# Two attention sums on two engines, low weights of two experts moved, reciprocals in two f16 halves

## The diff under test

For the last two pairs the exponentials are added up in two sums: GpSimd keeps the tiles of SHARED (pair 6: 2, 4, 6, 8, 10, 11; pair 7: 2, 4, 6, 8, 10) in ACC, VectorE adds the others in a buffer of its own (DACC, in the space of Z), and the denominators are the column sums of both, accumulated in one bank. In pair 7 the last tile's values are weighed between the two parts. The low weights of experts 6 and 7 are made by VectorE between the experts, and TensorE waits for them only at these experts. The reciprocals of pairs 0 to 6 are scaled by 4096 and split into two f16 numbers; two f16 products spread them in place of the float32 one, and the division scales back.

```diff
 CHUNKS = [(0, 401), (401, 400), (801, 400), (1201, 400)]
 NCH = len(CHUNKS)
 WSCALE = 256.0
+RSCALE = 4096.0
 KSCALE = 16.0
 CROOT = 0.70710678
 RING = 3
...
         PB = sb("PB", [P, PR, 512], F32)
         OO = sb("OO", [P, 2, TC], F32)
         REC = sb("REC", [P, 2 * 4], F32)
+        RHL = sb("RHL", [P, 2, 4], F16)
         ACC = sb("ACC", [P, 2, 512], F32)
         Z = sb("Z", [P, 2, NT, E], F32)
         FIRST = sb("FIRST", [P, 1], F32)
...
         out_done = sem("out_done")
 
         ADDS = KT - 2
+        SHARED = {L1.iters - 2: (2, 4, 6, 8, 10, 11), L1.iters - 1: (2, 4, 6, 8, 10)}
+        LATE = (NEXP - 2, NEXP - 1)
+        DACC = [Z[:, i].rearrange("p i e -> p (i e)") for i in range(2)]
 
         def chunk_of(l, n, c):
 
...
 
             return l == 1 and AHEAD <= n + 2 < PAIRS
 
-        def adds_before(n, t):
-
-            return ADDS * n + t - 2
+        def halved(l, n):
+            return l == 1 and n < L1.iters - 1
+
+        def pool_tiles(n):
+            return SHARED.get(n, range(2, KT))
+
+        def own_tiles(n):
+            return [t for t in range(2, KT) if t not in pool_tiles(n)]
+
+        def pool_added(n, t):
+            return sum(len(pool_tiles(i)) for i in range(n)) + sum(v <= t for v in pool_tiles(n))
+
+        def own_added(n, t):
+            return sum(len(own_tiles(i)) - 1 for i in SHARED if i < n) + max(1, sum(v <= t for v in own_tiles(n)) - 1)
 
         block = es.enter_context(nc.Block())
 
...
                                             in1=KAB[p][rows, 0, j, c0:c0 + w], op=ALU.subtract).then_inc(kv_lo, 1)
             pool.wait_ge(kv_lo, 2 * NCH * AHEAD)
 
-            for n in range(L1.iters - 1):
-                for t in range(2, KT):
+            for n in range(L1.iters):
+                for t in pool_tiles(n):
                     s = n * KT + t
                     kr = keys(t)
                     pool.wait_ge(exp_done[1], s + 1)
                     if t == 2:
                         pool.wait_ge(acc_begun, n + 1)
                     else:
-                        pool.wait_ge(p_added, adds_before(n, t))
+                        pool.wait_ge(p_added, pool_added(n, t) - 1)
                     nc.gpsimd.tensor_tensor(out=ACC[0:kr, n % 2, :], in0=ACC[0:kr, n % 2, :], in1=PB[0:kr, s % PR, :],
                                             op=ALU.add).then_inc(p_added, 1)
             inverse_root(3)
...
                     bn, bt = divmod(s - PR, KT)
                     if bt < 2:
                         act.wait_ge(acc_begun, bn + 1)
-                    elif bn == L1.iters - 1:
-                        act.wait_ge(d_added, bt - 1)
+                    elif bt in pool_tiles(bn):
+                        act.wait_ge(p_added, pool_added(bn, bt))
                     else:
-                        act.wait_ge(p_added, adds_before(bn, bt) + 1)
+                        act.wait_ge(d_added, own_added(bn, bt))
                 nc.scalar.activation(PB[0:kr, s % PR, :], SBANK[s % 2][0:kr, :], ACT.Exp, scale=L1.scale).then_inc(exp_done[1], 1)
 
             def expert_high(e, i):
...
             def reciprocals(l, n):
                 L = LS[l]
                 dve.wait_ge(den_done[l], n + 1)
-                nc.vector.reciprocal(REC[:, 0:NT * L.heads], EBANK[:, 0:NT * L.heads]).then_inc(rec_done[l], 1)
+                last = nc.vector.reciprocal(REC[:, 0:NT * L.heads], EBANK[:, 0:NT * L.heads])
+                if halved(l, n):
+                    link(last)
+                    link(nc.vector.tensor_scalar(RHL[:, 0, :], REC[:, 0:4], RSCALE, None, ALU.mult))
+                    last = nc.vector.scalar_tensor_tensor(out=RHL[:, 1, :], in0=REC[:, 0:4], scalar=RSCALE, in1=RHL[:, 0, :],
+                                                          op0=ALU.mult, op1=ALU.subtract)
+                last.then_inc(rec_done[l], 1)
 
             def divide(l, n, tile=None):
 
                 at = slice(0, TC) if tile is None else slice(P * tile, P * tile + P)
                 dve.wait_ge(rec_spread[l], n + 1)
                 dve.wait_ge(osb_done[l], n + 1)
-                last = nc.vector.tensor_tensor(OO[:, 1, at], EBANK[:, at], OO[:, 0, at], ALU.mult)
+                last = nc.vector.scalar_tensor_tensor(out=OO[:, 1, at], in0=EBANK[:, at], scalar=1 / RSCALE if halved(l, n) else 1.0,
+                                                      in1=OO[:, 0, at], op0=ALU.mult, op1=ALU.mult)
                 if l == 0:
 
                     link(last)
...
                 nc.vector.scalar_tensor_tensor(out=EW[e][1][:, half], in0=estage[e][:, half], scalar=WSCALE, in1=EW[e][0][:, half],
                                                op0=ALU.mult, op1=ALU.subtract).then_inc(e_low, 1)
 
-            def add_last(t):
-
+            def add_own(n, t):
+
+                first, second = own_tiles(n)[:2]
+                if t == first:
+                    return
                 kr = keys(t)
-                n = L1.iters - 1
                 s = n * KT + t
+                acc = DACC[n % 2]
                 dve.wait_ge(exp_done[1], s + 1)
-                if t == 2:
-                    dve.wait_ge(acc_begun, n + 1)
+                if t == second:
+                    dve.wait_ge(kv_lo, 2 * NCH * AHEAD)
+                    nc.vector.tensor_tensor(acc, PB[:, (n * KT + first) % PR, :], PB[:, s % PR, :], ALU.add).then_inc(d_added, 1)
                 else:
-                    dve.wait_ge(d_added, t - 2)
-                nc.vector.tensor_tensor(ACC[0:kr, n % 2, :], ACC[0:kr, n % 2, :], PB[0:kr, s % PR, :], ALU.add).then_inc(d_added, 1)
+                    dve.wait_ge(d_added, own_added(n, t) - 1)
+                    nc.vector.tensor_tensor(acc[0:kr], acc[0:kr], PB[0:kr, s % PR, :], ALU.add).then_inc(d_added, 1)
 
             def last_heads(l):
                 n = LS[l].iters - 1
...
                         for c in L1.plan[u] if n + 1 < L1.iters else ():
                             chunk_max(n + 1, c)
 
+                        if u == 0 and n - 1 in SHARED:
+                            add_own(n - 1, KT - 1)
                         if n == 0 and u == 1:
                             queries1_low(2)
                         if fills(1, n) and u - 1 in FSLOTS[:1 + NCH]:
...
                                 queries1_low(n + 2)
                             else:
                                 keys1_low(n + 2, step - 1)
-                        if u in split_slots(n)[1]:
+                        if n not in LATE and u in split_slots(n)[1]:
                             expert_low(n, split_slots(n)[1].index(u))
                         if u == 2:
                             begin_sum(n)
-                        if n == L1.iters - 1 and u >= 3:
-                            add_last(u - 1)
+                        if n in SHARED and u - 1 in own_tiles(n):
+                            add_own(n, u - 1)
                         if n and u == L1.den_at:
                             reciprocals(1, n - 1)
                         if n and u == L1.spread_at + 1:
...
                             add_heads(1, n - 1)
                         if u == L1.turn_at - 1 and n + 1 < L1.iters:
                             negate_max(1, n + 1)
-                add_last(KT - 1)
+                add_own(L1.iters - 1, KT - 1)
                 last_heads(1)
 
             dve.wait_ge(identity, 1)
...
                     hidden_low(e + 2)
                 else:
                     add_expert(e)
+                if e < 2 * len(LATE):
+                    expert_low(LATE[e // 2], e % 2)
 
         @block.tensor
         def _(pe):
...
                               start=t == 0, stop=t == KT - 1)
                 last.then_inc(pv_done[1], 1)
 
+            def column_sums(acc, begin, end):
+                for qt in range(NT):
+                    for j in range(2):
+                        at, cols = L1.heads * qt + j, TC * j + P * qt
+                        last = tiled(64, EBANK[:, at:at + 1], acc[:, cols:cols + P], ONES[:, 0:1], start=begin and (end or at == 0),
+                                     stop=end and (begin or at == 2 * NT - 1))
+                return last
+
             def denominators(l, n):
 
                 if n:
...
                         at = L0.heads * qt
                         last = tiled(WIDE0, EBANK[:, at:at + L0.heads], OO[:, 0, P * qt:P * qt + P], SEL[:, 0:P:L0.slot], start=True, stop=True)
                 else:
-                    pe.wait_ge(*((d_added, ADDS) if n == L1.iters - 1 else (p_added, ADDS * (n + 1))))
-                    for qt in range(NT):
-                        for j in range(2):
-                            at, cols = L1.heads * qt + j, TC * j + P * qt
-                            last = tiled(64, EBANK[:, at:at + 1], ACC[:, n % 2, cols:cols + P], ONES[:, 0:1], start=True, stop=True)
+                    pe.wait_ge(p_added, pool_added(n, KT - 1))
+                    last = column_sums(ACC[:, n % 2], True, n not in SHARED)
```

(19 more changed lines are left out.)

## What the kernel has to compute

```python
x = x + tanh(g_xattn[0]) * L0_xattn(layernorm(x), ctx)       # 16 heads of 16, ALiBi
x = x + tanh(g_ffn[0]) * L0_ffn(layernorm(x))                # weights on an fp6 grid

def L1_xattn(query, ctx):
    q, k, v = heads(query @ w_q), heads(ctx @ w_k), heads(ctx @ w_v)   # 16 heads of 64, 1601 keys
    attn = softmax(einsum('bhqd,bhkd->bhqk', q, k) * 64 ** -0.5)
    return merge(einsum('bhqk,bhkd->bhqd', attn, v)) @ w_o
x = x + tanh(g_xattn[1]) * L1_xattn(layernorm(x), ctx)

def L1_ffn(tokens):
    topk_vals, topk_idx = top_k(tokens @ router_w.T, 2)
    weights = softmax(topk_vals)
    h = gelu(einsum('td,edf->etf', tokens, w1))              # 8 experts, 256 -> 512 -> 256
    out = einsum('etf,efd->etd', h, w2)
    return sum(weights[..., None] * gathered(out, topk_idx), axis=1)
x = x + tanh(g_ffn[1]) * L1_ffn(layernorm(x))
```

## The kernel as it stood

| | |
|---|---|
| median of 3 runs | 400.75 us (400.61 to 400.81) |
| the profiled execution's own time | 400.26 us |
| span of its slowest core | 398.4 us (cores: 396.7 to 398.4) |
| mean granted TensorE clock | 0.987 to 0.991 of full speed |
| TensorE busy | 374.1 us (94%) |
| VectorE busy | 299.2 us (75%) |
| ScalarE busy | 241.5 us (61%) |
| GpSimd busy | 169.7 us (43%) |

### One profiled run, no edit

The page is one execution under the profiler, slowest core; times in us unless marked ns, Lnnn a source line. Parts: engine busy times, 40 slices in busy tenths (PEclk is TensorE's granted clock), DMA queues, the critical chain, the costliest instruction groups (busy, mean ns, idle before and its releaser), DMA issues.

```text
span 398.4 us, 12072 instructions; the slowest of 8 cores (396.7 to 398.4 us)
## 1 busy us (share of the span) xinstructions
PE 374.1 (94%) x5162; PEld 275.5 (69%) x5162; DVE 299.2 (75%) x510; ACT 241.5 (61%) x455; POOL 169.7 (43%) x177
## 2 busy tenths in 40 slices
PE   5999999999999988799999999999999989999997
PEld 5555533333345865568888988989888758788886
DVE  8689897979766878879788787887878597547443
ACT  2543478897864447677587576775866583234442
POOL 6286000789004003287765647646377690000000
PEclk9699999999999999999999999999999998999999
DMA  7637534230001013103102131031310700000000
GB/s 174 167 70 155 125 111 123 79 126 21 2 2 44 2 36 112 41 2 107 45 14 96 45 107 44 7 104 44 107 43 4 212 1 2 2 2 2 1 2 28
DMA packets 15902, 23.99 MB, mean 60 GB/s; under 512 B 1995, under 2 KB 11276, under 8 KB 15848
## 3 DMA queue, kind: packets, MB, share of 16 engines
q1 hardware_dynamic: 14600, 22.40, 20.6%
q0 software_dynamic: 832, 0.53, 0.6%
q10 hardware_dynamic: 416, 0.28, 0.4%
HBM read 16.81 MB, written 0.26 MB: 43 GB/s over the span
## 4 chain that ended last, share of the span: by engine, by line
PE 73%; DVE 12%; ACT 6%; POOL 4%; issue 3%; DMA 2%; SPq 0%; POOLq 0%; ACTq 0%; DVEq 0%
PE banks L1226 47%; PE banks L1462 9%; PE banks L1399 5%; POOL ACC L568 4%; ACT PB L682 3%; PE banks L1378 3%; DVE MX L940 3%; PE banks L1353 3%; PE banks L1232 2%; DVE MX L948 2%; DMA U<-ctx_t 2%; PE banks L1491 1%; DVE U L1018 1%; DVE WQ L1018 1%; PE banks L1250 1%
## 5 line engine op out<-in xcount | busy, mean ns | idle before, releaser
L568 POOL TENSOR_TENSOR ACC<-ACC,PB 128x512 f32<-128x512 f32 (+1 forms) x77 | 106.8, 1387 | 59.7 <-DVE ACC L1003 32.1
L940 DVE TENSOR_REDUCE MX<-banks 128x1 f32<-128x400 f32 (+1 forms) x128 | 69.1, 570 | 31.3 <-PE banks L1226 30.7
L698 ACT ACTIVATE PB<-banks 128x512 f32<-128x512 f32 (+1 forms) x104 | 61.1, 594 | 25.7 <-PE banks L1226 24.6
L948 DVE TENSOR_REDUCE MX<-banks 128x2 f32<-128x802 f32 x64 | 61.5, 990 | 10.8 <-PE banks L1353 5.9
L682 ACT ACTIVATE PB<-banks 128x512 f32<-128x512 f32 (+1 forms) x104 | 55.4, 596 | 15.4 <-PE banks L1378 11.7
L1462 PE MATMUL banks<-PB,R 128*64 128x256 f32 (+1 forms) x312 | 42.5, 385 | 0.0
L1226 PE MATMUL banks<-QA,R 128*64 128x256 f16 x312 | 40.7, 277 | 0.8 <-ACT PB L698 0.5
L1226 PE MATMUL banks<-QB,R 128*64 128x256 f16 x312 | 40.7, 276 | 0.0
L1226 PE MATMUL banks<-W1H,CTH 128*64 128x128 f16 (+2 forms) x338 | 37.1, 219 | 0.0
L1226 PE MATMUL banks<-W1L,CTH 128*64 128x128 f16 (+2 forms) x338 | 37.1, 219 | 0.0
L1226 PE MATMUL banks<-W1H,CTL 128*64 128x128 f16 (+2 forms) x338 | 37.1, 219 | 0.0
(11 more groups left out here) (196 smaller groups left out, 816.1 us busy)
## 6 DMA issues: line engine op xcount, KB each, us to landing
S<-w SPq DMA_DIRECT2D x14, 512.0 KB, 5.5
R<-R SPq DMA_DIRECT2D x12, 200.1 KB, 3.1
U<-W1H SPq DMA_DIRECT2D x12, 100.1 KB, 3.5
U<-ctx_t SPq DMA_DIRECT2D x3, 400.0 KB, 9.3
R<-wk SPq DMA_DIRECT2D x2, 512.0 KB, 4.0
R<-wv SPq DMA_DIRECT2D x2, 512.0 KB, 4.0
WQ<-wq SPq DMA_DIRECT2D x2, 512.0 KB, 3.9
WO<-wo SPq DMA_DIRECT2D x2, 512.0 KB, 4.2
```

Of the source, the lines that this page charges most:

```text
L568: nc.gpsimd.tensor_tensor(out=ACC[0:kr, n % 2, :], in0=ACC[0:kr, n % 2, :], in1=PB[0:kr, s % PR, :], op=ALU.add).then_inc(p_added, 1)
L698: nc.scalar.activation(PB[0:kr, s % PR, :], SBANK[s % 2][0:kr, :], ACT.Exp, scale=L1.scale).then_inc(exp_done[1], 1)
L940: nc.vector.tensor_reduce(MX[:, i, qt, ch:ch + 1], MBANK[c % 2][:, 0:w], axis=AX.X, op=ALU.max).then_inc(mx_reduced[1], 1)
L948: nc.vector.tensor_reduce(MX0[:, h, qt, :, ch], BANKS[PLACE0["m", n, k]][:, :, 0:SPAN], axis=AX.X, op=ALU.max).then_inc(mx_reduced[0], 1)
```

## A guess before measuring

The prediction took TensorE as the bound until pair 5 and GpSimd's chain of additions in pair 6, which should become bound by TensorE. Sum: 400.75 - 2.4 - 1.75 + 0.3 + 0.1 = 397.0 us, between 395.8 and 398.6.

## On the chip

The kernel needs nearly the same time, 0.49% more.

| | before | after |
|---|---|---|
| median | 400.78 us | 402.68 us |
| ratio, 95% interval | | 1.0049 (1.0038 to 1.0059) |
| span of the slowest core | 398.4 us | 401.2 us |
| granted clock, pairs 6 and 7 | 0.86 in the 12.57 us behind the gap | 0.69 in 5.45 us behind another gap |

What follows compares the result with a forecast made beforehand.

Steps and rivals of the forecast that it cites:

- Two more small linked operations, in slack, charged 0.1 us: VectorE, each pair: two more small linked operations, perhaps 0.5 us a pair, lie in slack; 0.1 us charged in all.
- Pair 6 becomes bound by TensorE, gaps of 2.4 us go, the clock holds and gives 1.75 us: Pair 6: fewer GpSimd additions remove 2.4 of 2.86 us of TensorE gaps; without the gap the clock holds, 1.75 us.
- The slower side of the forecast: Linked operations delay maxima, all seven pairs lose 0.7 us; gap before pair 7's denominators merely moves: 401.6 us, chance 0.04.
- Its other term: All seven pairs: linked operations delay the maxima that free TensorE's banks, a loss of 0.7 us each.
- The sums and the low weights are worth 2.4 us of gaps and 1.75 us of clock, less 0.3 us: Pair 6 and behind it: gains of 2.4 us in gaps and 1.75 us in clock, up to 0.3 us lost at the end.
- The 0.3 us for a late last addition: Very end: TensorE sums one part early; if GpSimd's last addition comes late, this costs up to 0.3 us.
- The spread is 0.44 us either way: Reciprocals' spread: eight passes of 128 columns before and eight after, 0.44 us either way.
- Low weights beside the experts have room: Beside the experts: VectorE is busy 20.68 of 44.80 us, so 9 us more of low weights have room.

## Afterwards

### Why the prediction was wrong

The forecast was a gain of 3.8 us, from 400.75 to 397.0 us; measured were 402.68 us, 1.9 us slower than before. The main cause: VectorE's scaling of the reciprocals to f16, an operation on 4 columns, waits for the addition that GpSimd is in the middle of. It takes 0.90 us, and TensorE, which needs the result for the spread, gets it late in each of pairs 1 to 5. With the scaling reading from PSUM instead, it took 0.16 us and the kernel 398.72 us, so the wait cost 4.0 us, 0.73 us in each of five pairs and a little more. The f16 spread gives 1.3 us of that back; the net loss by the split into halves is 2.6 us, 0.53 us a pair: with the float32 spread put back, and all else as changed, the kernel took 400.04 us. A second cost of nearly the same size took away most of what the two sums should have given.

1. "Two more small linked operations, in slack, charged 0.1 us": this step failed. The cost that was put at 0.1 us measured 2.6 us net, as the operations were not in slack. The chain at this point is VectorE's queue (maxima, low parts of the keys, begin of the sum, reciprocals), and before the change it arrived just in time: TensorE had no gap there, and that was read as slack. Slack is the time between VectorE's result and TensorE's need of it, and the forecast did not read it: in the kernel before, a middle pair's reciprocals ended at 290.66 us and the spread began at 291.10, so it was 0.44 us. The added duration also came out as 1.1 us a pair (from 293.60 to 294.73 us in the kernel after), not 0.5, because the scaling began inside a GpSimd addition and ended with it. Even 0.5 us would have been more than the slack. Applied to the kernel before alone, the halves made it 403.10 us against 400.74, so nothing else of the change is needed for the loss. With the reciprocals written to PSUM and both halves made from there, the same three operations took 0.16 to 0.19 us each in the middle of a GpSimd addition, and the kernel took 398.72 us. That settles the wait as one for reading from SBUF, not the price of an operation or of a link (the next operation waiting for its end). The Trainium skill, SBUF — State Buffer, section "SBUF: two separate sides", says that VectorE and GpSimd share a pair of ports as an exclusive lock, held for a whole instruction, and that a VectorE operation asks for it in a 2-port mode or with two inputs from SBUF; by that rule the scaling, which reads one float32 tensor from SBUF, waits for the end of the addition if it runs in a 2-port mode. The trace agrees on the wait: 0.90 us, and it ends within 0.03 us of the addition. No run here shows the mode itself.

2. "Pair 6 becomes bound by TensorE, gaps of 2.4 us go, the clock holds and gives 1.75 us": the mechanism was right for GpSimd's chain of additions, but this step failed too, as it did not ask what VectorE's new additions stand in front of. VectorE works in order. Its addition of the exponentials of tile 9 was put ahead of the negation of the next pair's maxima, beside GpSimd it took 1.55 us instead of 0.69, and TensorE waited 1.79 us. The granted clock then averaged 0.69 over 5.45 us, a loss of 1.7 us, where it had averaged 0.86 over 12.57 us (1.75 us) before: the same gap with the same bill, a few tiles earlier. That is the slowest core; behind the same gap the clock fell on four of the eight cores. The slower side of the forecast had named that the gap might merely move, at a chance of 0.04. Its sum, 400.75 + 4.9 - 4.1 = 401.6 us, does not fit its own words, since a gap that merely moves does not give the 4.1 us; without them it comes to 405.7 us. Its other term was 0.7 us in all seven pairs, by late maxima; measured were 0.53 us net in five, by late reciprocals. With only the negation moved ahead of the addition the kernel took 399.94 us, 2.74 us less than the changed one: 1.34 us of gap, and the rest, 1.40 us, fits the clock, whose rows showed 1.00 again on all eight cores.

3. "The sums and the low weights are worth 2.4 us of gaps and 1.75 us of clock, less 0.3 us": the right mechanism once the two waits are gone, and 0.8 us too much. With the float32 spread and the negation moved the kernel took 397.40 us against 400.45, 3.05 us less, where the forecast had 2.4 + 1.75 - 0.3 = 3.85. The 0.3 us for a late last addition was not seen: TensorE had no wait before the last denominators. What the forecast put at nothing is TensorE's own work on the second sum: 16 more column sums in each of pairs 6 and 7. A group of 16 takes 0.44 us, so I estimate 0.9 us for both. Over pairs 6 and 7, from the first products behind pair 6's maxima to the last denominators, TensorE's idle time fell from 3.04 to 0.82 us (2.2 us, forecast 2.4), but its busy time only from 31.69 to 30.76 us, although the clock that held should have taken 1.7 us off it. A gap of 0.45 us ahead of the negated maxima is left; VectorE's second sum stands in that chain too (its addition of tile 7), and whether moving that as well would close it was not tried. A gap of 0.4 us stood at these maxima before the change too.

4. "The spread is 0.44 us either way": wrong, on the good side. The number of products in the trace is the same (8), their pace is not: 0.25 us from the f16 spread to the next product, 0.43 us for the float32 one. Over seven pairs this is 1.34 us (397.40 against 396.06 us), a gain that the changed kernel had in it and did not show, as the wait ahead of the spread was larger.

5. "Low weights beside the experts have room": right. Each took 1.22 us there instead of 2.2 us beside GpSimd, and TensorE's run over the experts stayed at 41.98 us.

All three parts with both waits removed took 396.06 us. The forecast missed because an engine that is 75% busy was taken as one with slack everywhere.

### What to carry to other kernels

Before adding an operation to an engine off the critical path, find the next thing TensorE takes from that engine and read how long it lay ready: here it was 0.44 us, and operations of 1.1 us put in front of it made TensorE 0.74 us late. Beside GpSimd's additions even a VectorE operation on 4 columns that read SBUF took most of an addition; taking its input from PSUM avoided this (0.16 us instead of 0.90). Where an engine works in order, put the result that another engine waits for ahead of bookkeeping such as partial sums, and when a long wait is removed, look for the one that takes its place, since on the slowest core each gap of 1.8 us cost as much again in granted clock. When work is split in two sums, count what it costs to join them: here 0.9 us of TensorE, by estimate.

### What the runs showed of the hardware

- VectorE operations with inputs in SBUF, alone and beside GpSimd additions of 1.27 us: scaling of 4 columns 0.17 and 0.90 us; addition of 512 float32 columns 0.69 and up to 1.55 us; low weights of 1024 columns 1.22 and 2.16 to 2.29 us. Reciprocals and maxima, which read PSUM, did not change (0.18 and 0.57 us).
- GpSimd pays too: its additions went from 1.27 to 1.50 us beside VectorE's additions and to 2.07 us beside the low weights.
- TensorE idle for 1.79 us in pair 6 was followed by a stretch at 1.2 GHz on four of the eight cores (pairs of f16 products of 256 columns 0.21 us apart instead of 0.11), and on the other four the granted clock stayed at 1.00 behind the same gap. With the float32 spread put back, one core of eight fell behind it. Behind an idle time of 0.45 us in the same place none did.
- Eight f16 products of 128 columns and 64 output rows, in two halves of the rows, took 0.25 us, eight float32 ones 0.43 us. The f16 ones are nearer to 4 x 128 columns at 2.4 GHz (0.21 us) than to 8 x 128 (0.43 us), as if the two halves ran side by side. The float32 ones gained from it as well: 0.054 us each, where 32 float32 products of 128 columns over all 128 output rows took 3.77 us, 0.118 us each. The Trainium skill, TensorE: Matmul & The Clock Gate, section "Part 3: Packing small matmuls — row/col tiling", describes products at different positions of the array running at once, and both rates agree with it.
